# The first MLP product of a graph-attention layer by one level of Strassen's scheme

## The chip, the cores and the metric

The kernel runs on the 8 cores of one Trainium2 chip, each core on its own 16 of the 128 graphs, with no traffic between cores. The metric is the device time in microseconds of the slowest core. Each core has five engines with queues of their own: PE (TensorE, matrix products), DVE (VectorE), ACT (ScalarE), POOL (GpSimd) and SP (here only a queue of DMA issues). Engines meet at semaphores alone: an instruction that waits holds up all that stands behind it in its queue.

## The reference

Per core x is 1024 tokens (16 graphs of 64 nodes) of 512 values. One layer is computed:

```python
nx = layernorm(x, ln1_g, ln1_b); q, k, v = nx@Wq+bq, nx@Wk+bk, nx@Wv+bv      # 8 heads of 64
attn = softmax(where(adj, q@k.T / 8, -1e9)); x = x + (attn@v) @ Wo + bo
nx = layernorm(x, ln2_g, ln2_b)
x = x + gelu(nx @ W1 + b1, exact) @ W2 + b2                                  # W1 512x2048, W2 2048x512
```

## The kernel before

The 1024 tokens are two tiles of 512 (TILES = 2, SL = 4 groups of 128 rows each). Groups of rows are counted 0 to 7; the second normalisation counts them on as 8 to 15 (12 to 15 are tile 1). Every large product is made in float32 precision from parts: an operand is cut into hi and lo (both fp32r), and `three` (L844) issues hi·lo, hi·hi and lo·hi, each a product of 128x128 by 128x512.

A weight is cut in two steps: ACT makes hi (`cut_hi`, L436), POOL makes lo = raw - hi (`cut_lo`, L360). Activations are cut on ACT and DVE: h, the hidden values, by `cut_h` (L716), a cast to h_hi (L727) and a subtraction to h_lo (L729).

Each engine's queue is written out by hand. On PE (from L1025): queries, keys and values of both tiles with the attention of tile 0 between them; then the attention of tile 1 with the hidden chunks 0 to 7 of tile 0 between its steps (L1070 to L1083); then `down` (the second MLP product, L1002) and `hidden` (the first, L973) of both tiles in turn. A hidden chunk is 128 of the 2048 hidden values for the 512 tokens of a tile, four k-chunks by three products; a `down` has twelve products, three into each of four accumulators. `project_out` (L963) is the product with Wo, `turn` (L909) four transposes.

For a group n of tile 1 the second normalisation is a chain: `project_out` on PE, `residual`, `row_stats`, `mean_and_variance` on DVE, `norm_power` (L355, the power -0.5) on POOL, `normalise` on DVE, `turn` on PE, `full_zT` (L442) on ACT. In the kernel before, all of this for tile 1 is written behind the attention, as tile 1's hidden chunks come only after tile 0's. `lo_o` (L701) cuts the attention's result, and `project_out` waits for it. ACT's `stash` (L498) takes a hidden chunk out of its bank, `exps` (L482) is the softmax's exponential, `out_pT` and `out_o` take transposed probabilities and attention results out of PSUM.

Of the kernel before, what the change touches and what calls it, by code (L numbers as in the profile page):

```python
# [65 lines left out]
def build_program():  # L66
# [26 lines left out]
    with ctx:  # L93
# [68 lines left out]
        w2 = [split_weight(f"w2_{c}", w2_slot[c], [P, DIM], w2_slot[c] + 1) for c in range(FC)]  # L162

# [26 lines left out]
        w1_loaded = [sem(f"w1_loaded{g}") for g in range(FC // KC)]  # L190
# [46 lines left out]
        def weight_chunk(k):  # L237
# [11 lines left out]
        V_CHUNK, Q_CHUNK, K_CHUNK, O_CHUNK, W1_CHUNK, W2_CHUNK = 0, KC, 2 * KC, 3 * KC, 4 * KC, 4 * KC + FC  # L249
# [13 lines left out]
        def turned(m):  # L263

            if m % 2 == 0 or SUBS <= m < SUBS + SL:
                return ps_zT[:, :, :]
            return ps_pT[:, :, :] if m < SUBS else ps_pair[:, 1, :].rearrange("p (c t) -> p c t", c=KC)

        def transposed_rows(m):
# [4 lines left out]
            return yT_hi[:, :, cols], yT_lo[:, :, cols], yT_full[:, :, cols]  # L274
# [11 lines left out]
        def _(sp):  # L286
# [61 lines left out]
        def _(pool):  # L348
# [32 lines left out]

            norm_power(0)
# [35 lines left out]
            for k in range(W1_CHUNK + 2 * KC, W1_CHUNK + FC):  # L418
                cut_lo(k)
# [3 lines left out]
            cut_lo(W2_CHUNK)  # L423
            cut_lo(W2_CHUNK + 1)
            for t in range(SL):
                norm_power(SUBS + SL + t)
                cut_lo(W2_CHUNK + 2 + t)
            for c in range(2 + SL, FC):
                cut_lo(W2_CHUNK + c)
# [5 lines left out]
        def _(act):  # L435
# [6 lines left out]
            def full_zT(m):  # L442
# [9 lines left out]
                if m == SUBS + SL:  # L452
                    act.wait_ge(unit_done, HIDDEN0 + FC)
# [43 lines left out]

            def stash(q):  # L498
# [623 lines left out]
```

## Time and profile before

| what | value |
|---|---|
| runs | 305.8, 306.32 and 339.4 us, median 306.32 |
| the profiled execution | 305.96 us, of it the slowest core's span 304.2 us |
| spans of the 8 cores | 302.5 to 304.2 us |
| PE busy | 295.7 us, 97% of the span |
| DVE, ACT, POOL busy | 138.1, 114.2, 104.1 us |
| chain that ended last | 89% PE |

Durations below come from the profiled execution. A row of a timeline begins with its start and its length in us; busy spans of matrix products overlap each other, so the time that one costs is the distance between starts.

### The profile page before, as it was taken

To read this page: it belongs to the slowest core of one execution; us is meant where nothing else is said; L and a number is where in the kernel's file an instruction comes from. 1 tells how busy PE (TensorE), PEld (TensorE's weight loads), DVE (VectorE), ACT (ScalarE), POOL (GpSimd) and SP (SyncE) were. 2 spreads that over 40 slices of the span, in tenths; PEclk is the share of its full clock that TensorE was granted. 3 is DMA by queue.
4 is the path that set the end of the run, shared out by engine and by line. 5 is a ranking of instruction groups with operands and counts; after the bars stand their busy time and mean duration, and the time that the engine had idled before them with its cause. 6 is when DMAs were issued, how large, how long until landed. Compare 5 with 4: busy or idle time off the path is not lost.

```text
span 304.2 us, 5105 instructions; the slowest of 8 cores (302.5 to 304.2 us)
## 1 busy us (share of the span) xinstructions
PE 295.7 (97%) x1789; PEld 240.4 (79%) x1789; DVE 138.1 (45%) x233; ACT 114.2 (38%) x224; POOL 104.1 (34%) x92
## 2 busy tenths in 40 slices
PE   6889999999999999999999999999999999999995
PEld 5668887777887877877888888888888888888883
DVE  3748622666564766643876214443612212122123
ACT  2567379243465753566931221650010010100100
POOL 1516963980052019858698134400000000000000
PEclk9999999999999999999999999999999999999999
DMA  6998000004013081042630000000210000000003
GB/s 169 306 262 277 10 2 1 0 2 140 2 35 107 0 227 51 22 119 71 149 131 0 0 2 0 0 2 0 96 43 2 0 0 0 2 0 0 2 0 139
DMA packets 9736, 18.04 MB, mean 59 GB/s; under 512 B 1000, under 2 KB 1136, under 8 KB 9712
## 3 DMA queue, kind: packets, MB, share of 16 engines
q1 hardware_dynamic: 9696, 17.71, 19.4%
q8 instruction: 15, 0.25, 0.3%
q14 instruction: 9, 0.07, 0.1%
q10 hardware_dynamic: 16, 0.00, 0.0%
HBM read 15.62 MB, written 2.10 MB: 58 GB/s over the span
## 4 chain that ended last, share of the span: by engine, by line
PE 89%; ACT 3%; issue 2%; DVE 2%; DMA 1%; POOL 1%; DVEq 0%; ACTq 0%; POOLq 0%
PE ps_unit L846 17%; PE ps_unit L848 16%; PE ps_unit L847 16%; PE ps_o L846 5%; PE ps_o L848 5%; PE ps_o L847 5%; PE ps_unit L905 3%; PE ps_pair L846 2%; PE ps_pT L846 2%; PE ps_pair L847 2%; PE ps_pair L848 2%; PE ps_pT L848 2%; PE ps_pT L847 2%; ACT zT_full L455 2%; PE ps_unit L989 2%
## 5 line engine op out<-in xcount | busy, mean ns | idle before, releaser
L727 DVE CAST h_hi<-h 128x512 fp32r<-128x512 f32 x32 | 16.2, 507 | 92.6 <-PE ps_o L848 91.0
L514 ACT ACTIVATE h<-ps_unit,cols_sb 128x512 f32<-128x512 f32 x24 | 16.5, 688 | 107.6 <-PE ps_unit L848 101.6
L364 POOL TENSOR_TENSOR w_lo<-w_raw,w_hi 128x512 fp32r<-128x512 f32 x32 | 43.8, 1387 | 38.3 <-ACT w_hi L440 38.1
L846 PE MATMUL ps_unit<-yT_lo,w_hi 128*128 128x512 f32 x120 | 47.6, 397 | 0.0
L848 PE MATMUL ps_unit<-yT_hi,w_lo 128*128 128x512 f32 x120 | 46.8, 390 | 0.0
L847 PE MATMUL ps_unit<-yT_hi,w_hi 128*128 128x512 f32 x120 | 46.7, 390 | 0.0
L729 DVE TENSOR_TENSOR h_lo<-h,h_hi 128x512 fp32r<-128x512 f32 x32 | 25.9, 811 | 3.3
L846 PEld LDWEIGHTS ps_unit<-yT_lo,w_hi 128*128 128x128 f32 x120 | 22.5, 188 | 4.9
L848 PEld LDWEIGHTS ps_unit<-yT_hi,w_lo 128*128 128x128 f32 x120 | 22.5, 188 | 4.8
L847 PEld LDWEIGHTS ps_unit<-yT_hi,w_hi 128*128 128x128 f32 x120 | 22.5, 188 | 4.4
L846 PE MATMUL ps_o<-w_lo,h_hi 128*128 128x512 f32 x64 | 24.9, 389 | 0.0
L848 PE MATMUL ps_o<-w_hi,h_lo 128*128 128x512 f32 x64 | 24.9, 389 | 0.0
L847 PE MATMUL ps_o<-w_hi,h_hi 128*128 128x512 f32 x64 | 24.9, 389 | 0.0
L358 POOL TENSOR_TENSOR rstd<-var_eps,neg_half 128x1 f32<-128x1 f32 x16 | 9.8, 615 | 33.1 <-DVE var_eps L645 33.0
L440 ACT ACTIVATE w_hi<-w_raw 128x512 fp32r<-128x512 f32 x32 | 18.8, 625 | 0.0
L847 PEld LDWEIGHTS ps_o<-w_hi,h_hi 128*128 128x128 f32 x64 | 12.0, 188 | 2.5
L848 PEld LDWEIGHTS ps_o<-w_hi,h_lo 128*128 128x128 f32 x64 | 12.0, 188 | 2.5
L846 PEld LDWEIGHTS ps_o<-w_lo,h_hi 128*128 128x128 f32 x64 | 12.0, 188 | 2.5
L638 DVE BATCH_NORM_STATS2 stats<-rows 128x6 f32<-128x512 f32 x16 | 11.1, 691 | 5.1 <-DMA rows<-x 4.6
L846 PE MATMUL ps_unit<-zT_lo,wk_hi 128*128 128x512 f32 x32 | 13.2, 413 | 0.0
L846 PE MATMUL ps_unit<-zT_lo,wq_hi 128*128 128x512 f32 x32 | 12.8, 400 | 0.2 <-ACT v L472 0.2
L846 PE MATMUL ps_pair<-w_lo,h_hi 128*128 128x512 f32 x32 | 12.8, 400 | 0.0
(123 smaller groups left out, 589.3 us busy)
## 6 DMA issues: line engine op xcount, KB each, us to landing
w_raw<-W SPq DMA_DIRECT2D x16, 256.0 KB, 4.6
w_raw<-W SPq DMA_DIRECT2D x4, 1024.0 KB, 7.2
rows<-x SPq DMA_DIRECT2D x8, 256.0 KB, 8.4
out<-rows SPq DMA_DIRECT2D x8, 256.0 KB, 2.2
wv_raw<-Wv SPq DMA_DIRECT2D x4, 256.0 KB, 6.4
wq_raw<-Wq SPq DMA_DIRECT2D x4, 256.0 KB, 8.7
wk_raw<-Wk SPq DMA_DIRECT2D x4, 256.0 KB, 9.0
wo_raw<-Wo SPq DMA_DIRECT2D x1, 1024.0 KB, 12.8
```

The lines of the kernel that those rows point to most:

```text
L358: pool.tensor_tensor(rstd[:, m, :], var_eps[:, m, :], neg_half[:, :], ALU.pow).then_inc(rstd_ready, 1)
L364: pool.tensor_tensor(lo, raw, hi.bitcast(FP32), ALU.subtract).then_inc(w_ready_pool, 1)
L440: act.activation(hi, raw, ACT.Copy).then_inc(w_hi_ready, 1)
L455: act.activation(full[:, c, :], turned(m)[:, c, :], ACT.Identity, bias=beta_col[:, c:c + 1], scale=g_col[:, c:c + 1]).then_inc(zT_full_rea ...
L514: act.activation(h[:, q % RING, :], ps_unit[BANK["hidden", q]][:, :], ACT.Gelu, bias=b1_col[:, q % FC:q % FC + 1])\
L638: dve.bn_stats(stats[:, m, :], rows[:, m % SUBS, :]).then_inc(stats_ready, 1)
L727: dve.tensor_copy(h_hi[:, q % 2, :], h[:, q % RING, :]).then_inc(h_hi_ready, 1)
L729: dve.tensor_tensor(h_lo[:, q % 2, :], h[:, q % RING, :], h_hi[:, q % 2, :].bitcast(FP32), ALU.subtract)\
L846: pe.matmul(ps, lhs_hi, rhs_lo, start=start, stop=False)
L847: pe.matmul(ps, lhs_hi, rhs_hi, start=False, stop=False)
L848: return pe.matmul(ps, lhs_lo, rhs_hi, start=False, stop=stop)
L905: ins = pe.matmul(ps_unit[t % 2][:, :], (zT_hi, zT_lo)[lhs][0][:, c, own], wv[rhs][:, c, :], start=k == 0, stop=k == len(products) - 1)
```

## The change

Both token tiles and both halves of W1 are made the 2x2 blocks of one product. Tile 0's tokens transposed are B11 (k-chunks 0, 1) and B21 (2, 3), tile 1's B12 and B22. Strassen's scheme in Winograd's form has seven half products instead of eight. P1 and P2 are the two halves of tile 0's hidden chunks 0 to 7 as before, with a copy (`snapshot`, ACT) of the bank between them; each of the other five (p6, p7, p4, p5, p3) has 8 chunks of six matrix products:

- weight sums, POOL (`sums`, per group j, two 128-wide chunks each): S2, S3 for groups 0 to 3, S1, S4 for 4 to 7, three additions a group; then hi on ACT (`left_hi`) and lo on POOL (`left_lo`);
- token sums, DVE (`right_sum`, four operations of 128x256 for each group of rows of tile 1), then hi on ACT (`right_hi`) and lo on DVE (`right_lo`, two operations for each of T2, T3, T4, T1, B22);
- sums of results, DVE, with an operand in PSUM: `u2`, `u3`, `c21`, `c22`, `c12`, one each of a chunk.

So tile 1 is normalised and turned before the MLP begins. PE's order after the attention of tile 1 is now as in the diff below; h is kept for more chunks, the W1 quarters are loaded by 28 DMAs of 256 KB (8 groups) instead of two of 1 MB, and the hidden chunks that have no stash of their own start in the sums.

```diff
@@ gpsimd @@
+            def sums(j):
+                raw = left_raw[j]
+                if j < PAIRS // 2:
+                    pool.wait_ge(left_loaded[j], 48)
+                    add_left(raw[3], raw[0], raw[1], ALU.subtract)
+                    add_left(raw[1], raw[1], raw[2], ALU.add)
+                    pool.wait_ge(left_sums, 3 * j + 2)
+                    add_left(raw[0], raw[1], raw[0], ALU.subtract)
...
+            def left_lo(j):
+                for k, (raw, hi, lo) in enumerate(left_group(j)):
+                    pool.wait_ge(left_hi_ready, left_first(j) + k + 1)
+                    pool.tensor_tensor(lo[:, :, :], raw[:, :, :], hi[:, :, :].bitcast(FP32), ALU.subtract)\
+                        .then_inc(left_ready, 1)
@@ scalar @@
+            snapshot(0)
+            out_pT(SL)
+            snapshot(1)
+            out_o(SL)
             stash(0)
-            out_pT(SL)
-            out_o(SL)
             exps(SL + 1)
...
+            def right_hi(name):
+                act.wait_ge(right_sums, 4 * SL - 1 if name == "T2" else 4 * SL)
+                if name == "T2":
+                    act.wait_ge(unit_done, HIDDEN0 + PAIRS)
+                for k in range(KC // 2):
+                    act.activation(right[name][0][:, k, :], right_raw[name][:, k, :], ACT.Copy)\
+                       .then_inc(right_hi_ready, 1)
...
+            right_hi("T2")
+            gelu(5)
+            right_hi("T3")
+            gelu(6)
+            right_hi("T4")
+            gelu(7)
+            left_hi(1)
+            cut_hi(W2_CHUNK + 8)
+            cut_hi(W2_CHUNK + 9)
+            left_hi(2)
+            gelu(8)
@@ vector @@
+            def right_sum(m):
+                own = slice(m % SL * P, (m % SL + 1) * P)
+                before = 4 * (m - SUBS - SL)
+                dve.wait_ge(zT_full_ready, KC * m)
+                dve.tensor_tensor(B11[:, :, own], B12[:, :, own], B11[:, :, own], ALU.subtract).then_inc(right_sums, 1)
+                dve.tensor_tensor(B12[:, :, own], B22[:, :, own], B12[:, :, own], ALU.subtract).then_inc(right_sums, 1)
+                dve.wait_ge(right_sums, before + 1)
+                dve.tensor_tensor(T2[:, :, own], B22[:, :, own], B11[:, :, own], ALU.subtract).then_inc(right_sums, 1)
+                dve.wait_ge(right_sums, before + 3)
+                dve.tensor_tensor(B21[:, :, own], B21[:, :, own], T2[:, :, own], ALU.subtract).then_inc(right_sums, 1)
+            def u3(c):
+                dve.wait_ge(p7_done, c + 1)
+                dve.wait_ge(u2_ready, c + 1)
+                dve.tensor_tensor(h[:, c, :], early_banks[c % 2][1], snap[:, c, :], ALU.add).then_inc(u3_ready, 1)
@@ tensor @@
+            def first_hidden_pair():
+                for q in range(2):
+                    await_bank(("hidden", q))
...
+            def p4(c):
+                pe.wait_ge(u3_ready, c + 1)
+                mixed(early_banks[c % 2][1], "A22", "T4", c, False).then_inc(p4_done, 1)
...
-            for q in range(FC - STASH):
-                down(q)
-                hidden(STASH + q)
-                if q in (1, 3):
-                    turn(SUBS + SL + q // 2)
...
+            turn(SUBS + SL + 2)
+            down(0)
+            down(1)
+            turn(SUBS + SL + 3)
+            for r in range(2, LEAD):
+                down(r)
+            for c in range(PAIRS):
+                p6(c)
+                p7(c)
+                down(LEAD + c)
+                p4(c)
+            for c in range(2):
+                p5(c)
+                down(FC - 2 + c)
+                p3(c)
+            for c in range(2, PAIRS):
+                p5(c)
+                down(FC - 4 + 2 * c)
+                down(FC - 3 + 2 * c)
+                p3(c)
```

Here PAIRS = 8 and LEAD = 6. In the attention of tile 1 the hidden chunks go by halves: for group t the first halves of chunks 2t and 2t + 1, `attend`, then the second halves and `project_out`. Three places of the queues show what else moved.

VectorE, attention of tile 1, the step of group 5. In the kernel before, from the mask of group 6 to the residual of group 5:

```order
L684 TENSOR_TENSOR probs<-ps_pair,mask 128x2x4x64
L689 TENSOR_REDUCE rowmax<-probs 128x8
L691 TENSOR_TENSOR probs<-probs,rowmax 128x512
L705 TENSOR_TENSOR oT_lo<-ps_o,oT_hi 128x4x64 x2
L695 TENSOR_REDUCE rowsum<-probs 128x8
```

And the same place of the changed kernel, with what each waits for:

```order
L931 TENSOR_TENSOR rows<-ps_unit,rows 128x512 [waits o_done,bo_added]
L855 BN_STATS stats<-rows 128x6 [waits x1_ready]
L860 BN_AGGR moments<-stats 128x2 [waits stats_ready]
L862 TENSOR_SCALAR var_eps<-moments 128x1 [waits moments_ready]
L901 TENSOR_TENSOR probs<-ps_pair,mask 128x2x4x64 [waits s_done]
L906 TENSOR_REDUCE rowmax<-probs 128x8 [waits masked]
L908 TENSOR_TENSOR probs<-probs,rowmax 128x512 [waits rowmax_ready]
L869 TENSOR_SCALAR z<-rows,moments,rstd 128x512 [waits zT_done,rstd_ready]
L922 TENSOR_TENSOR oT_lo<-ps_o,oT_hi 128x4x64 [waits oT_hi_ready] x2
```

The statistics of group 12 and its normalisation, L869, which waits for POOL's power, now stand ahead of the cut of the attention's result, L922.

GpSimd, the changed kernel, from the second half of W1's cuts (w_1_lo, with the value bias v_66 between) on:

```order
L470 TENSOR_TENSOR w_1_lo<-w_1_raw,w_1_hi 128x512 [waits w_hi_ready]
L476 TENSOR_TENSOR v_66<-v_66,bv_row 128x512 [waits unit_out]
L470 TENSOR_TENSOR w_1_lo<-w_1_raw,w_1_hi 128x512 [waits w_hi_ready]
L464 TENSOR_TENSOR rstd<-var_eps,neg_half 128x1 [waits vareps_ready]
L470 TENSOR_TENSOR w_0_lo<-w_0_raw,w_0_hi 128x512 [waits w_hi_ready]
L470 TENSOR_TENSOR w_1_lo<-w_1_raw,w_1_hi 128x512 [waits w_hi_ready]
L464 TENSOR_TENSOR rstd<-var_eps,neg_half 128x1 [waits vareps_ready]
L489 TENSOR_TENSOR left_raw_101<-left_raw_98,left_raw_99 128x512 [waits left_loaded0]
```

The powers (L464) of groups 12 and 13 moved ahead, but the first one still stands behind every cut of W1's first half; in the kernel before fourteen more operations stood between.

VectorE, the changed kernel, while PE is at `down` 2 to 5: the last `right_sum` (L954 to L959) and the cuts (`right_lo` L965, `cut_h` L944 and L946):

```order
L954 TENSOR_TENSOR yT_full<-yT_full 128x2x128 [waits zT_full_ready]
L955 TENSOR_TENSOR yT_full<-yT_full 128x2x128
L957 TENSOR_TENSOR t_raw<-yT_full 128x2x128 [waits right_sums]
L959 TENSOR_TENSOR yT_full<-yT_full,t_raw 128x2x128 [waits right_sums]
L944 CAST h_hi<-h 128x512 [waits h_ready,mlp_done]
L946 TENSOR_TENSOR h_lo<-h,h_hi 128x512 [waits h_hi_ready]
L965 TENSOR_TENSOR T_lo<-t_raw,T_hi 128x512 [waits right_hi_ready] x2
```

In the kernel before the cuts of h for these chunks had only normalisations between them.

## Rows read from the trace of the kernel before

**Rows 1.** Spans and clocks of the cores.

```profile
core 3: 304.2 us, clock 1.000
```

**Rows 2.** The page, parts 1 and 2: busy time, granted clock.

```profile
PE 295.7 (97%) x1789; PEld 240.4 (79%) x1789; DVE 138.1 (45%) x233; ACT 114.2 (38%) x224; POOL 104.1 (34%) x92
...
PEclk9999999999999999999999999999999999999999
```

**Rows 3.** What PE waited for: us in total, times, longest.

```profile
PE ps_unit L1022 <- POOL ident L352: 1.9, 1, 1.9
...
PE ps_unit L846 <- ACT v L472: 0.2, 1, 0.2
```

**Rows 4.** Timeline of ACT: gelu of successive chunks, one down and one hidden apart.

```profile
174.47 0.69 ACT L514 ACTIVATE h<-ps_unit,cols_sb 128x512 f32<-128x512 f32 x1 [4.70 <-PE ps_unit L848]
...
179.91 0.69 ACT L514 ACTIVATE h<-ps_unit,cols_sb 128x512 f32<-128x512 f32 x1 [4.23 <-PE ps_unit L848]
```

**Rows 5.** Chain of waits, first hidden chunk to group 5: start, us, what.

```profile
105.50 2.87 PE ps_unit L989 x12
108.37 0.44 PE ps_pT L942 x4
108.81 0.62 PE ps_pair L933 x32
...
110.33 0.62 PE ps_o L958 x32
...
115.94 0.44 PE ps_pT L942 x4
```

**Rows 6.** Timeline of ACT, attention of tile 1.

```profile
105.60 0.60 ACT L472 ACTIVATE v<-ps_unit 128x512 f32<-128x512 f32 x1
...
112.48 1.14 ACT L440 ACTIVATE w_hi<-w_raw 128x512 fp32r<-128x512 f32 x2
```

**Rows 7.** Timeline of POOL.

```profile
113.24 1.29 POOL L364 TENSOR_TENSOR w_lo<-w_raw,w_hi 128x512 fp32r<-128x512 f32 x1 [12.06 <-ACT w_hi L440]
...
121.63 6.90 POOL L364 TENSOR_TENSOR w_lo<-w_raw,w_hi 128x512 fp32r<-128x512 f32 x5
...
149.79 0.55 POOL L358 TENSOR_TENSOR rstd<-var_eps,neg_half 128x1 f32<-128x1 f32 x1 [2.61 <-DVE var_eps L645]
...
156.28 10.04 POOL L364 TENSOR_TENSOR w_lo<-w_raw,w_hi 128x512 fp32r<-128x512 f32 x7
```

**Rows 8.** Timeline of DVE, 122 to 161 us.

```profile
122.20 0.76 DVE L705 TENSOR_TENSOR oT_lo<-ps_o,oT_hi 128x256 fp32r<-128x256 f32 x2 [1.68 <-ACT oT_hi L494]
...
144.51 1.52 DVE L727 CAST h_hi<-h 128x512 fp32r<-128x512 f32 x1
...
147.66 0.68 DVE L714 TENSOR_TENSOR rows<-ps_unit,rows 128x512 f32<-128x512 f32 x1
...
149.60 0.69 DVE L638 BATCH_NORM_STATS2 stats<-rows 128x6 f32<-128x512 f32 x1
...
154.38 1.52 DVE L652 TENSOR_SCALAR z<-rows,moments,rstd 128x512 f32<-128x512 f32 x1
...
156.34 1.77 DVE L729 TENSOR_TENSOR h_lo<-h,h_hi 128x512 fp32r<-128x512 f32 x1
160.35 0.44 DVE L727 CAST h_hi<-h 128x512 fp32r<-128x512 f32 x1 [2.24 <-PE ps_o L848]
160.90 1.59 DVE L729 TENSOR_TENSOR h_lo<-h,h_hi 128x512 fp32r<-128x512 f32 x1
```

**Rows 9.** Timeline of DVE where POOL had nothing to do.

```profile
177.14 0.43 DVE L727 CAST h_hi<-h 128x512 fp32r<-128x512 f32 x1 [3.76 <-PE ps_o L848]
177.67 0.69 DVE L729 TENSOR_TENSOR h_lo<-h,h_hi 128x512 fp32r<-128x512 f32 x1
...
183.72 0.54 DVE L652 TENSOR_SCALAR z<-rows,moments,rstd 128x512 f32<-128x512 f32 x1
```

**Rows 10.** DMA issues: KB each, median us to landing.

```profile
w_raw<-W SPq DMA_DIRECT2D x4, 1024.0 KB, 7.2
```

More of the change, by code:

```diff
@@ L422, in _ @@
                 add_b2(n)
[L423 to L429, printed above, removed]
+            cut_lo(W2_CHUNK + 12)
+            cut_lo(W2_CHUNK + 13)
+            sums(3)
+            left_lo(3)
+            cut_lo(W2_CHUNK + 14)
+            cut_lo(W2_CHUNK + 15)
+            for j in range(PAIRS // 2, PAIRS):
+                sums(j)
+                left_lo(j)
             for n in range(SL, SUBS):
@@ L853, in await_bank, with await_last_in_bank @@
                     return
-                kind, k = LAST_IN_BANK[step]
+                await_last_in_bank(*LAST_IN_BANK[step])
+            def await_last_in_bank(kind, k):
                 if kind == "unit":
@@ L1002, in down, with products @@
-            def down(q, subs=range(SL)):
-                i, c = q // FC, q % FC
-                pe.wait_ge(h_parts_ready, q + 1)
+            def products(ps, lhs, rhs, first, between=None):
+                for k in range(KC // 2):
+                    if k and between is not None:
+                        between()
+                    ins = three(ps, lhs[0][k], lhs[1][k], rhs[0][k], rhs[1][k], first and k == 0,
+                                k == KC // 2 - 1, adds_on=not first)
+                return ins
@@ new lines, in hidden_half @@
+            def hidden_half(q, half, between=None):
+                if half == 0:
+                    await_bank(("hidden", q))
+                else:
+                    pe.wait_ge(snap_out, q + 1)
+                ks = range(2 * half, 2 * half + 2)
+                if q % KC == 0:
+                    for k in ks:
+                        await_weight(pe, W1_CHUNK + q + k)
+                cols = slice(q % KC * P, (q % KC + 1) * P)
+                weights = [[w1[q // KC][lhs][:, k, cols] for k in ks] for lhs in range(2)]
+                ins = products(ps_unit[BANK["hidden", q]][:, :], weights, [[y[:, k, :] for k in ks] for y in (yT_hi, yT_lo)],
+                               half == 0, between)
+                ins.then_inc((p1_done, unit_done)[half], 1)
@@ new lines, in mixed @@
+            def mixed(ps, lhs_name, rhs_name, c, first):
+                hi, lo, ready = left_of(lhs_name, c)
+                if c % 2 == 0:
+                    pe.wait_ge(left_ready, ready)
+                if c == 0:
+                    pe.wait_ge(right_ready, 2 * RIGHT.index(rhs_name) + 2)
+                cols = slice(c % 2 * P, (c % 2 + 1) * P)
+                weights = [[w[:, k, cols] for k in range(KC // 2)] for w in (hi, lo)]
+                return products(ps, weights, [[y[:, k, :] for k in range(KC // 2)] for y in right[rhs_name]], first)
@@ L1006, in down, with p3 @@
+            def p3(c):
+                pe.wait_ge(c22_ready, c + 1)
+                mixed(late_banks[c % 4], "S4", "B22", c, False).then_inc(p3_done, 1)
+            def down(r, subs=range(SL)):
+                i, k, c = r // FC, r % FC, w2_chunk(r)
+                pe.wait_ge(h_parts_ready, r + 1)
                 if i == 0:
```

451 lines of the change are left out of this document (327 added, 124 removed).

## The prediction

> **What bounds the kernel now.** I began with the cores: all eight within 1.7 us and the clock at 1.000 [rows 1], so one core tells for all. The busy times then say that TensorE is the bound, 97% of the span, while no other engine has half of it [rows 2]. The list of what TensorE waited for closes the matter: its longest wait is 1.9 us, before the first product, and after the first 20 us it waits for nothing longer than 0.2 us [rows 3]. So whatever takes products away shortens the span one for one, as long as TensorE is still fed; and each microsecond that TensorE is made to wait is lost, as there is no slack anywhere from 20 us to the end.
>
> **What goes: 48 products.** The first MLP product had 32 hidden chunks x 4 x 3 = 384 products of 128x512. Now there are seven half products x 8 chunks x 6 = 336. The price of one is read where one `down` and one `hidden` (24 products) lie between two gelus: 179.91 - 174.47 = 5.44 us, 0.227 us each [rows 4]. Gain: 48 x 0.227 = 10.9 us. Six products are 1.36 us, twelve 2.72. The number of transposes, scores and attends stays.
>
> **What comes, and what covers it.** ScalarE gets 8 snapshots, 20 left_hi and 10 right_hi for 8 cuts of W1 and 4 of tokens that go. VectorE gets 16 token sums, 10 right_lo and 40 sums of results, less 4 token cuts; a result sum reads one operand from PSUM, and such an operation takes 0.68 us [rows 8]. In the mixed loop a step of TensorE is 30 products, 6.8 us; VectorE's share is c21, u2, u3 (2.1) and a cut of h, 1.1 alone and 3.1 beside GpSimd (below), 5.2 us; hidden. In the last loop a step is 36 products, 8.2 us, against 1.4 + 2 x 1.1 on VectorE; hidden. GpSimd gets 24 sums and 20 left_lo for 8 cuts: 36 more operations of about 10.04 / 7 = 1.43 us [rows 7], 52 us. It was idle after 194 us, so the sum is covered as a whole; what counts is what stands behind what. The 28 loads of 256 KB stand in SP's queue behind waits that pass in good time (group 0 is released at about 124 us and, judged by 7.2 us for 1 MB [rows 10], is there by 132, when GpSimd comes to it).
>
> **The attention of tile 1.** I followed the queues with the durations of the rows.
>
> (a) The first pair of hidden chunks waits for both banks, and the second is free only when ScalarE has copied unit 23, 105.60 + 0.60 [rows 6], where the first chunk began at about 105.4 before [rows 5]. With what the reordering gives back, the step of group 5 begins at 116.3 instead of 115.94 [rows 5]: **+0.3 us**.
>
> (b) The step of group 5. TensorE needs 0.44 + 0.62 + 24 x 0.227 + 0.62 = 7.1 us [rows 5] to `project_out`(5), so it is there at 123.4. That product waits for lo_o(5), and lo_o(5) now stands behind normalise(12), which waits for GpSimd's power; that stands behind seven operations, four cuts of W1 and three biases. They ran from 113.24 to 121.63 + 6.90 / 5 = 123.0 [rows 7], and they begin 1.1 us later now, since ScalarE takes two snapshots and the exponentials ahead of the cuts that were at 112.48 [rows 6]. Power done at 124.1 + 0.55 = 124.7; the normalisation, beside the cut of W2 that GpSimd takes up at once, 1.52 us [rows 8]; lo_o 0.76 [rows 8]; project_out(5) begins at 127.1. **+3.7 us**; 2.7 if the normalisation takes 0.54 [rows 9]. In groups 6 and 7 the same chain has room: the power of 13 comes at 132.7 and lo_o(6) is done at 137, just when TensorE needs it; tile 1's attention ends at 149.8.
>
> **TensorE waits during down 0 to 5.** Before, hidden chunks stood between these; now only `down`s, 16.3 us, and VectorE has to give in that time seven cuts of h, the residual and statistics of group 15 (149.60 - 147.66 = 1.9 us [rows 8]), a normalisation, two right_sums and six right_lo. A token sum has half the elements of a subtraction of 0.69; no row has one, and I take 0.45, between 0.38 (lo_o's two in 0.76 [rows 8]) and 0.69. Alone that is 7 x 1.1 + 1.9 + 0.5 + 2 x 1.8 + 6 x 0.7 = 18 us: more than the 16.3. And it is not alone. Where GpSimd works through cuts, VectorE's cast takes 1.52 us instead of 0.43, its subtraction 1.59 instead of 0.69, its normalisation 1.52 instead of 0.54 [rows 8, 9]; an operation with an operand in PSUM, right behind, keeps its 0.68 [rows 8]. Each such operation waits for one of GpSimd's 1.29 us. Along the queues, from 149.8:
>
> - down 0 waits for cut 0, behind right_sum(13), whose last parts meet the cuts of W2 chunks 2 and 3 (147.4 to 150.3): 151.7, **+1.4**.
> - down 1 waits for cut 1, behind residual and statistics (2 us): **+0.6**.
> - down 2 waits for normalise(15) and cut 2 beside W2 chunks 4 and 5: **+0.8**.
> - down 3 waits for cut 3, behind right_sum(14) (1.8 us) and beside W2 chunk 6: 163.1, **+1.4**.
> - down 4 waits for cut 4, behind the four parts of right_sum(15). GpSimd is at W2 chunk 7 and the three sums of group 1: 4 x 1.55 + 1.2 = 7.4 us, 170.5, against 165.8 when down 3 ends: **+4.7**.
> - p4(0) waits for u3(0), which stands behind T3's, cut 6's and T4's six operations; GpSimd comes back at 173.8 with left_lo(1), so 0.7 + 5 x 1.7, then u2 and u3: 183.8 against 181.6; with 0.3 for down 6: **+2.5**.
>
> Behind that I find no stall: group 1 to 3 of the weight sums are there 5 us or more before their products, and gelu(8), which stands on ScalarE behind left_hi(2), comes 1 us before down 8 needs it.
>
> **The sum.** Waits: 0.3 + 3.7 + 1.4 + 0.6 + 0.8 + 1.4 + 4.7 + 2.5 = 15.4 us if every such operation meets one of GpSimd's. If none did, only 0.3 + 2.7 + 0.5 + 0.4 = 3.9 would be left (the 0.5 and 0.4 are gelu(0) with its table load and the statistics ahead of cuts 0 and 1). Of the five casts, subtractions and normalisations shown beside GpSimd's cuts four waited and one, the cast at 160.35, took 0.44 [rows 8]; so I take a fifth off the contended part: 15.4 - 0.2 x 11.5 = 13.1. Forecast 305.96 - 10.9 + 13.1 = **308.2 us**, 2.2 over the profiled execution, 1.9 over the median of 306.32 (0.6%).
>
> The Trainium skill has the rule for this in SBUF — State Buffer, "SBUF: two separate sides": the pair of ports that GpSimd and VectorE share is an exclusive lock, held for a whole instruction by whoever starts first, and VectorE needs it with two SBUF inputs or in a two-port mode. By that rule alone no operation would slip through and the sum would be 310.5 us. The trace agrees in kind (1.52 against 0.43, and 0.68 for the PSUM operand), the cast at 160.35 doesn't.
>
> **Rivals.**
>
> *The collisions stay rare.* GpSimd waits for ScalarE's hi parts between its pairs of cuts, and then VectorE runs free. For it: GpSimd's cuts come in pairs, with ScalarE's transposed copies between. Against it: 36 more operations, and in exactly this window. 305.96 - 10.9 + 3.9 = 299.0 us, 296 to 302.
>
> *TensorE's clock falls in the new waits* (the slower side). Two waits, before project_out(5) and down 4, are 3.7 and 4.7 us, where the longest so far is 1.9 [rows 3] and the granted clock was full all along [rows 2]. If the clock went to its lower level, the product or `down` behind each, 2.72 us, would take 5.44: 308.2 + 2 x 2.7 = 313.6 us, and more if other waits follow before it has risen. It decides from the point where a wait is long enough for the chip, which no row here shows; for it speaks that both are about double of anything seen, against it that the waits seen left no mark.
>
> On that the Trainium skill, TensorE: Matmul & The Clock Gate, Part 1, says that the slow clock is the default and that activity releases it. No row here shows a fall.
>
> *GpSimd becomes the pace.* If its operations take 1.7 us throughout, left_hi(2) holds ScalarE so long that gelu(8) and down 8 come late: eight operations from 173.8 on, 8 x 0.3 - 1 = +1.4, and later groups a little: 310 to 312 us.
>
> *The change doesn't save the products.* Counting the 128x512 products in the queues gives 1152 and 1104, so this is out.
>
> **Chances.** The forecast (303 to 313) 0.52; rare collisions 0.24; clock 0.17; GpSimd 0.07. Under 2% a change of this kernel can't well be told from none: 300.2 and 312.4 us are the bounds. Faster: three quarters of the second case and a little of the first, 0.20. Slower: two thirds of the clock, a third of GpSimd's, a seventh of the forecast, 0.22. Within: 0.58. The forecast's own range is 303 to 313; to hold 8 in 10 the range takes in most of the second case's value and the clock's: 298.5 to 315.
>
> **What would show it.** 336 products instead of 384 in the first MLP product, and 0.227 us each. Among TensorE's waits one of 2.5 to 4 us at project_out(5) that ends with lo_o, and behind it GpSimd's power of group 12 after the last cut of W1's first half. Waits at down 0 to 4, the longest at down 4. VectorE's casts and subtractions at 1.5 us while GpSimd works. From p4(0) to the end no wait over 1 us. It would be wrong if the power came before 122 us, if VectorE's operations in the window took 0.4 and 0.7 us, if TensorE's products cost more than 0.227 us behind a wait, or if waits appear in the two loops, which I take for covered.

## The result, and the profile after

The changed kernel takes **311.72 us** (median of four executions, 310.95 to 312.81), the kernel before, timed beside it, 305.97 (median of 305.80, 305.97 and 306.32). Now and then an execution falls into a slower state, here one of the kernel before at 339.4 us; the times below leave these out. The ratio is 1.0189, interval 1.0148 to 1.0229: slower by 1.9%, well clear of the noise, 3.5 us over the forecast of 308.2 and inside its own range of 303 to 313. The profiled execution took 311.96 us, with a span of 310.4.

The cores come first, as in [rows 1].

```profile
core 2: 307.9 us, clock 0.994
...
core 6: 310.4 us, clock 0.972
```

The clock is no longer 1.000, and not the same on all cores. Next parts 1, 2 and 5 of the page, to be read against [rows 2].

```profile
PE 291.0 (94%) x1741; PEld 234.6 (76%) x1741; DVE 197.8 (64%) x295; ACT 128.7 (41%) x250; POOL 158.8 (51%) x128
...
PEclk9699999999999999899999599999999999999999
...
L946 DVE TENSOR_TENSOR h_lo<-h,h_hi 128x512 fp32r<-128x512 f32 x24 | 28.3, 1179 | 2.5
```

TensorE has 1741 instructions, 48 fewer, as the change promised. Its busy time fell by 4.7 us, not by 10.9, so the remaining products took longer; its idle time rose from 304.2 - 295.7 = 8.5 to 310.4 - 291.0 = 19.4 us. A subtraction for h_lo takes 1.18 us on average, against 0.69 alone [rows 9]. The list of TensorE's waits (us in total, times, longest) says whom it waited for; the row for ident belongs to the first 20 us, as do two for z that are left out.

```profile
PE ps_pair L1135 <- DVE h_lo L946: 6.0, 4, 4.6
PE ps_unit L1135 <- DVE oT_lo L922: 2.7, 1, 2.7
PE ps_unit L1372 <- POOL ident L458: 1.9, 1, 1.9
...
PE ps_unit L1284 <- ACT v L623: 1.1, 1, 1.1
PE ps_unit L1135 <- DVE h L976: 1.1, 1, 1.1
```

Where they lie, in the timeline of TensorE on core 6 (start, duration, what; idle time before it in brackets): the last transposes of group 4, then the first hidden pair, project_out(5), down 0, down 2, down 4, p4(0).

```profile
102.62 0.60 PE L1207 MATMUL ps_zT<-ident,z 128*128 128x128 f32 x4
...
107.11 1.17 PE L1284 MATMUL ps_unit<-yT_hi,w_hi 128*128 128x512 f32 x4 [1.14 <-ACT v L623]
...
128.24 0.47 PE L1135 MATMUL ps_unit<-wo_lo,oT_hi 128*128 128x512 f32 x1 [2.75 <-DVE oT_lo L922]
...
129.65 0.63 PE L1137 MATMUL ps_unit<-wo_hi,oT_lo 128*128 128x512 f32 x1
130.07 0.63 PE L1135 MATMUL ps_unit<-wo_lo,oT_hi 128*128 128x512 f32 x1
...
154.87 0.47 PE L1135 MATMUL ps_pair<-w_lo,h_hi 128*128 128x512 f32 x1 [0.92 <-DVE h_lo L946]
...
161.62 0.47 PE L1135 MATMUL ps_pair<-w_lo,h_hi 128*128 128x512 f32 x1 [0.22 <-DVE h_lo L946]
...
171.99 0.77 PE L1135 MATMUL ps_pair<-w_lo,h_hi 128*128 128x512 f32 x1 [4.64 <-DVE h_lo L946]
...
177.39 0.40 PE L1136 MATMUL ps_pair<-w_hi,h_hi 128*128 128x512 f32 x1
...
186.63 0.47 PE L1135 MATMUL ps_unit<-T_lo,left_part 128*128 128x512 f32 x1 [1.10 <-DVE h L976]
```

The starts are to be read: behind the waits of 2.75 and 4.64 us products stand about 0.43 us apart (129.65 to 130.07; behind down 4 each start is 0.43 us from the next up to 176.8), and from 177.39 on they last 0.40 and stand 0.23 apart again. The windows of core 6 show the clock with it (its columns: window, length, busy time of PE, PEld, DVE, ACT, POOL, then the granted clock, DMA share, GB/s).

```profile
168.00:172.00 4.00, 0.01 (x1) 0.04 (x1) 3.90 (x4) 4.00 (x9) 3.04 (x3) 0.78 0.00 0
172.00:176.00 4.00, 4.00 (x10) 3.13 (x11) 3.90 (x5) 2.77 (x6) 3.16 (x2) 0.50 0.00 0
...
190.00:300.00 110.00, 109.74 (x485) 90.55 (x484) 71.81 (x91) 27.36 (x44) 59.47 (x41) 1.00 0.19 56
```

0.50 is the lower level, 1.2 GHz. From 190 us on TensorE is full and at full clock. The cause of the wait at down 4 stands in the timelines of VectorE and GpSimd.

```profile
161.62 0.42 DVE L955 TENSOR_TENSOR yT_full<-yT_full 128x256 f32<-128x256 f32 x1
...
164.29 1.51 DVE L955 TENSOR_TENSOR yT_full<-yT_full 128x256 f32<-128x256 f32 x1
165.72 1.51 DVE L957 TENSOR_TENSOR t_raw<-yT_full 128x256 f32<-128x256 f32 x1
167.34 1.30 DVE L959 TENSOR_TENSOR yT_full<-yT_full,t_raw 128x256 f32<-128x256 f32 x1
168.57 1.49 DVE L944 CAST h_hi<-h 128x512 fp32r<-128x512 f32 x1
170.17 1.57 DVE L946 TENSOR_TENSOR h_lo<-h,h_hi 128x512 fp32r<-128x512 f32 x1
...
184.79 0.68 DVE L971 TENSOR_TENSOR snap<-ps_unit,snap 128x512 f32<-128x512 f32 x1
```

```profile
164.19 2.76 POOL L470 TENSOR_TENSOR w_lo<-w_raw,w_hi 128x512 fp32r<-128x512 f32 x2 [3.90 <-ACT w_hi L593]
166.92 4.27 POOL L489 TENSOR_TENSOR left_raw<-left_raw,left_raw 128x512 f32<-128x512 f32 x3
172.84 4.96 POOL L512 TENSOR_TENSOR left_part<-left_raw,left_part 128x512 fp32r<-128x512 f32 x3 [1.65 <-ACT left_part L681]
```

A token sum takes 0.42 us while GpSimd is idle (161.62) and 1.51 as soon as it works (164.29). VectorE's five operations up to h_lo take 7.4 us, where alone they take 2.4. The operation with a PSUM operand (184.79) keeps its 0.68, as in [rows 8]. The Trainium skill, SBUF — State Buffer, "SBUF: two separate sides", calls that an exclusive lock, held for a whole instruction by whichever of the two starts first. The trace agrees: from 164 to 185 us VectorE begins thirteen casts, sums and subtractions on SBUF alone while GpSimd is at work, and twelve of them take about a microsecond longer than alone. The thirteenth, the cast at 172.86, takes 0.41; it is looked at under e4_fill.

**The time by legs.** One core's timeline compares best with another's from event to event (a leg). The table is worked out from the starts in the timelines of all eight cores of each profiled execution; the end is that of the core's span. z is the last transposes of group 4 (102.62 on core 6), H the first hidden chunk, P5 project_out(5), D0 and D4 down 0 and down 4, p4 is p4(0). Cores of a kernel agree to about 0.3 us unless several values stand there; the number of cores is in brackets.

| us | z to H | H to P5 | P5 to D0 | D0 to D4 | D4 to p4 | p4 to end | z to end |
|---|---|---|---|---|---|---|---|
| before | 3.23 | 18.0 | | | | | 202.0 |
| after | 4.49 | 21.1 | 25.0 (2), 26.3 to 26.6 (6) | 17.1 | 14.65 | 123.8 | 206.1, 207.8 |
| e1_power | 4.49 | 18.2 | 24.9 | 17.15 (4), 16.1 (4) | 14.65 (4), 16.8 (4) | 123.7, 125.3 (2) | 203.1, 204.3, 205.9 |
| e2_nosums | 4.46 | 21.1 | 25.0 (3), 26.5 (5) | 14.3 (6), 14.1 (2) | 11.0, 11.6 (2) | 123.2 | 199.0, 200.4 to 201.2 |
| e3_gate | 4.49 | 21.1 | 25.0 (2), 26.6 (5), 27.9 (1) | 14.3 | 11.0, 12.6 (1) | 124.4 | 200.3, 201.9, 203.4 |
| e4_fill | 4.49 | 21.1 | 25.0 | 17.2 | 15.8 | 123.8, 125.3 (2) | 207.3, 208.9 |
| e5_both | 4.49 | 18.2 | 24.9 | 14.3 (6), 14.1 (2) | 11.0, 12.6 (1) | 123.2 | 196.1, 197.6 |
| e6_tuned | 3.34 | 18.6 | 25.1 | 14.3 (6), 14.1 (2) | 11.0, 12.6 (2) | 123.3 | 195.5, 197.2 |
| e7_table | 4.49 | 21.1 | 25.2 (2), 26.9 (6) | 17.1, 16.1 (1) | 14.65, 16.8 (1) | 123.8 | 206.4, 208.0, 209.2 |
| e8_pair | 3.34 | 18.6 | 24.9 | 14.3 | 11.0 | 123.3 | 195.4 |
| e9_w2gate | 3.34 | 18.6 | 24.9 | 12.3 | 11.3 | 124.5 | 194.9 |

Two things are seen at once. Six cores of the changed kernel lose 1.3 to 1.6 us behind project_out(5), two don't, at the same wait of 2.75 us: that is the clock. And D4 to p4 is 14.65 us on all eight, although the number of products at 0.43 us behind down 4 goes from 7 to 11 and TensorE's wait before p4(0) from 1.0 to 1.9 us: TensorE doesn't set that leg.

### The profile page after: what moved, and what is told of

Same layout as the page of the kernel before. It is cut to its first block, busy times and chain, and to the rows that moved or that the text cites. A ratio compares the mean times of both kernels' runs of the same rounds, so it can differ in the third digit from the quotient of the medians.

```text
span 310.4 us, 5304 instructions; the slowest of 8 cores (307.7 to 310.4 us)
## 1 busy us (share of the span) xinstructions
PE 291.0 (94%) x1741; PEld 234.6 (76%) x1741; DVE 197.8 (64%) x295; ACT 128.7 (41%) x250; POOL 158.8 (51%) x128
## 4 chain that ended last, share of the span: by engine, by line
PE 74%; DVE 8%; issue 7%; ACT 6%; POOL 3%; DMA 1%; DVEq 0%; ACTq 0%; POOLq 0%
PE ps_unit L1135 11%; PE ps_unit L1137 10%; PE ps_unit L1136 10%; PE ps_unit L1194 4%; PE ps_pair L1135 4%; PE ps_o L1135 4%; PE ps_o L1136 4%; PE ps_o L1137 4%; PE ps_pair L1137 4%; PE ps_pair L1136 4%; ACT zT_full L606 2%; PE ps_pT L1137 2%; PE ps_pT L1135 2%; PE ps_pT L1136 2%; DVE h_hi L944 2%
## 5 line engine op out<-in xcount | busy, mean ns | idle before, releaser
L470 POOL TENSOR_TENSOR w_lo<-w_raw,w_hi 128x512 fp32r<-128x512 f32 x24 | 33.0, 1391 | 31.8 <-ACT w_hi L593 31.8
L489 POOL TENSOR_TENSOR left_raw<-left_raw,left_raw 128x512 f32<-128x512 f32 x24 | 35.3, 1479 | 1.7
L512 POOL TENSOR_TENSOR left_part<-left_raw,left_part 128x512 fp32r<-128x512 f32 x20 | 30.0, 1523 | 11.4 <-ACT left_part L681 11.4
L464 POOL TENSOR_TENSOR rstd<-var_eps,neg_half 128x1 f32<-128x1 f32 x16 | 9.5, 598 | 41.1 <-DVE var_eps L862 40.9
L946 DVE TENSOR_TENSOR h_lo<-h,h_hi 128x512 fp32r<-128x512 f32 x24 | 28.3, 1179 | 2.5
L673 ACT ACTIVATE h<-h,cols_sb 128x512 f32<-128x512 f32 x16 | 11.5, 719 | 38.4 <-DVE h L980 36.1
L944 DVE CAST h_hi<-h 128x512 fp32r<-128x512 f32 x24 | 16.8, 701 | 13.6 <-PE ps_o L1137 11.3
L681 ACT ACTIVATE left_part<-left_raw 128x512 fp32r<-128x512 f32 x20 | 11.6, 622 | 22.7 <-POOL left_raw L489 22.7
L673 ACT ACTIVATE snap<-snap,cols_sb 128x512 f32<-128x512 f32 x8 | 5.8, 721 | 32.1 <-DVE snap L988 32.1
L1135 PE MATMUL ps_pair<-w_lo,h_hi 128*128 128x512 f32 x32 | 13.1, 411 | 6.1 <-DVE h_lo L946 6.0
L1135 PE MATMUL ps_unit<-wo_lo,oT_hi 128*128 128x512 f32 x32 | 13.1, 410 | 2.8 <-DVE oT_lo L922 2.7
L884 DVE TENSOR_TENSOR zT_lo<-zT_full,zT_hi 128x512 fp32r<-128x512 f32 x8 | 5.5, 692 | 15.7 <-ACT zT_hi L615 15.7
L869 DVE TENSOR_SCALAR z<-rows,moments,rstd 128x512 f32<-128x512 f32 x12 | 11.1, 922 | 6.5 <-POOL rstd L464 6.5
L606 ACT ACTIVATE yT_full<-ps_zT,cols_sb 128x128 f32<-128x128 f32 x32 | 12.0, 460 | 6.2 <-PE ps_zT L1207 6.2
L1136 PEld LDWEIGHTS ps_o<-w_hi,h_hi 128*128 128x128 f32 x64 | 12.3, 192 | 2.7
L1137 PEld LDWEIGHTS ps_o<-w_hi,h_lo 128*128 128x128 f32 x64 | 12.3, 192 | 2.7
L1135 PEld LDWEIGHTS ps_o<-w_lo,h_hi 128*128 128x128 f32 x64 | 12.3, 192 | 2.6
```

The lines of the kernel that those rows point to most:

```text
L470: pool.tensor_tensor(lo, raw, hi.bitcast(FP32), ALU.subtract).then_inc(w_ready_pool, 1)
L489: pool.tensor_tensor(out[:, :, :], a[:, :, :], b[:, :, :], sign).then_inc(left_sums, 1)
L512: pool.tensor_tensor(lo[:, :, :], raw[:, :, :], hi[:, :, :].bitcast(FP32), ALU.subtract)\
L606: act.activation(full[:, c, :], turned(m)[:, c, :], ACT.Identity, bias=beta_col[:, c:c + 1], scale=g_col[:, c:c + 1]).then_inc(zT_full_rea ...
L673: ins = act.activation(h_rows(r), h_rows(r), ACT.Gelu, bias=b1_col[:, c:c + 1])
L681: act.activation(hi[:, :, :], raw[:, :, :], ACT.Copy).then_inc(left_hi_ready, 1)
```

## The experiments

The theory: the new time is VectorE waiting for GpSimd, at two places (normalise(12) behind the power; token sums and cuts behind the weight sums), and on top the clock's fall. Rivals: it is the clock alone; or the number of operations, wherever they stand.

**e1_power**: the power of group 12 after the second of GpSimd's four pairs.

```diff
                 if k < SL - 1:
                     add_bv(SL + 1 + k)
-            norm_power(SUBS + SL)
+                if k == 1:
+                    norm_power(SUBS + SL)
```

> One line moved on GpSimd: the power of group 12 stands after the second cut of W1's second 512 columns instead of after the fourth. Theory (queue order): the 2.7 us that project_out of group 5 waits for lo_o end, and with them the eight slow products behind (0.43 instead of 0.23 us, 1.6 us): 311.7 - 4.2 = 307.5 us, clock 1.00 between 117 and 132 us. Rival (the wait only changes its releaser: mask, shift and the contended normalisation of group 12 on VectorE are as late as the power): at most 1 us, 310.7 or more.

Measured 307.5 us, 1.0033 [1.0021, 1.0045]. The wait for oT_lo is gone and P5 comes 2.9 us earlier; the fall behind it is gone on all cores (25.0 or 26.6 became 24.9). So this edit alone shows one wait and its clock, 4.5 us; 4.2 were measured. On the slowest core, core 7, something came in its place:

```profile
182.72 0.47 PE L1136 MATMUL ps_unit<-T_lo,left_part 128*128 128x512 f32 x1 [1.91 <-POOL left_part L512]
```

On four cores the operations of VectorE and GpSimd interlock differently. GpSimd's pair of W2 cuts starts a tenth of a microsecond later against the token sums of group 15: level with the second sum (159.26 and 159.25 on core 7), where on the other four cores it starts inside the first (158.96, the second sum at 159.04, on core 1). The second sum then keeps its 0.42 us, and down 4 comes 1.05 us earlier. But behind it a pair of T cuts takes 2.37 us instead of 1.28 and the next cast of h 1.51 instead of 0.41, so p4(0) stands 2.15 further behind down 4: 1.1 lost. The profile puts that wait down to GpSimd's left_part, which came last by a little; VectorE's u3(0) is 2.1 us later by itself. Two of the four lose another 1.6 behind it. What shifts GpSimd by that tenth isn't shown.

**e2_nosums**: the 24 weight sums left out, each replaced by a tiny memset on the same semaphore. The kernel then multiplies by parts of W1 that are not the sums, so its output is not the layer's; it serves for the time alone.

> GpSimd's 24 weight sums are left out (three tiny memsets of a group signal in their place, a fourth quarter of W1 is loaded where a sum lay), its 20 left_lo stay; so the weights of five of the seven half products are not the sums. Theory (shared port): right_sum of group 15 meets no sum any more, three of its parts take 0.42 instead of 1.3 to 1.5 us, so down 4 waits about 1.5 instead of 4.6 us and TensorE's clock does not fall behind it (2.3 us): 311.7 - 3.1 - 2.3 = 306.3 us. Rival (VectorE's own list of 18 us is what counts, GpSimd's part in it is small): down 4 still waits 3.5 us or more, 310.5 us or more.

Measured 305.0 us, 0.9963 [0.9943, 0.9982]. D0 to D4 gets 2.8 us shorter, D4 to p4 3.7, the loops 0.6: 7.1 us between cores without a fall at project_out(5) (206.1 to 199.0). The wait at project_out(5), which has no weight sum before it, stays, and so does its clock. As waits and slow products behind down 4 went together here, the rival "clock alone" is left to e4_fill.

**e3_gate**: all the work stays, but GpSimd holds group 1's sums until VectorE has done group 15's token sums and the first T cuts.

```diff
+            pool.wait_ge(right_ready, 6)
             sums(1)
             left_lo(1)
...
-            pool.wait_ge(b2_loaded, 16)
-            for n in range(SL):
-                add_b2(n)
             cut_lo(W2_CHUNK + 12)
             cut_lo(W2_CHUNK + 13)
             sums(3)
             left_lo(3)
+            pool.wait_ge(b2_loaded, 16)
+            for n in range(SL):
+                add_b2(n)
...
+            gelu(8)
             left_hi(2)
-            gelu(8)
```

> GpSimd does all its work, but starts the weight sums of group 1 only when VectorE has cut T4 (a wait for right_ready 6); gelu(8) stands ahead of left_hi(2) on ScalarE, and the four b2 additions of tile 0 behind group 3. Theory (shared port): from 167 to 185 us VectorE's casts and subtractions take 0.4 and 0.7 us, down 4 waits under 1 us, p4(0) not at all, no slow clock there: 311.7 - 3.8 - 1.1 - 2.3 = 304.5 us, and group 1 is ready 3 us before p6(2). Rival (GpSimd is the pace): the 10 us that it loses come back as waits at p6(2), p6(4) or p6(6), 309 us or more.

Measured 307.20 us, 1.0032 [1.0013, 1.0051]: 4.5 us gained, not 7.2. The legs D0 to D4 and D4 to p4 fell by 2.8 and 3.65, as if the sums weren't there, so it is their place and not their number. What remained of the wait at down 4 came from the last W2 cuts: two token sums still meet them. The rest of the difference to 7.2 is a new wait, 0.6 us behind p4(0), and the fall at project_out(5), which this edit doesn't touch and which on the slowest core, core 3, began with the first product and cost 1.3 us more than in the changed kernel.

```profile
164.85 1.51 DVE L956 TENSOR_TENSOR yT_full<-yT_full 128x256 f32<-128x256 f32 x1
166.29 1.51 DVE L958 TENSOR_TENSOR t_raw<-yT_full 128x256 f32<-128x256 f32 x1
167.90 0.43 DVE L960 TENSOR_TENSOR yT_full<-yT_full,t_raw 128x256 f32<-128x256 f32 x1
168.25 0.42 DVE L945 CAST h_hi<-h 128x512 fp32r<-128x512 f32 x1
168.77 0.69 DVE L947 TENSOR_TENSOR h_lo<-h,h_hi 128x512 fp32r<-128x512 f32 x1
```

```profile
169.72 0.47 PE L1136 MATMUL ps_pair<-w_lo,h_hi 128*128 128x512 f32 x1 [1.81 <-DVE h_lo L947]
...
245.87 0.47 PE L1136 MATMUL ps_pair<-w_lo,h_hi 128*128 128x512 f32 x1 [1.09 <-DVE h_lo L947]
```

The wait at 245.87 is the held sums of a later group: left_hi(5) stands ahead of gelu(16) on ScalarE.

**e4_fill**: identity products into a free bank, 12 before project_out(5) and 22 before down 4, so that TensorE isn't idle while it waits.

```diff
+                if t == 1:
+                    pe.wait_ge(zT_full_ready, KC * (SUBS + SL - 1))
+                    fill(zT_bank, 12)
                 project_out(n)
...
+                if r == 4:
+                    pe.wait_ge(stash_out, PAIRS)
+                    fill(ps_unit[0], 22)
                 down(r)
```

> Nothing of the change is moved; TensorE gets 12 small products of the identity into a free bank ahead of project_out of group 5 and 22 ahead of down 4, where it waits 2.7 and 4.6 us. Theory (clock): the waits end where they ended, but the granted clock stays at 1.00 behind both, so the slow products (8 and 12, 0.43 instead of 0.23 us) cost 1.6 and 2.3 us less: 307.8 us. Rival (the products behind a wait are slow for another reason, or the small products lengthen the waits as much as they save): 311.5 us.

Measured 312.44 us, 1.0213 [1.0174, 1.0252], 4.6 us above what I expected. The windows and waits of core 6:

```profile
106.00:160.00 54.00, 52.47 (x452) 41.92 (x453) 35.78 (x67) 31.82 (x65) 28.05 (x23) 1.00 0.34 87
160.00:184.00 24.00, 21.14 (x114) 17.36 (x112) 23.48 (x20) 10.39 (x21) 19.59 (x14) 1.00 0.18 59
184.00:188.00 4.00, 2.63 (x7) 2.07 (x8) 2.79 (x4) 0.67 (x2) 4.00 (x3) 0.70 0.02 4
```

```profile
173.80 0.47 PE L1135 MATMUL ps_pair<-w_lo,h_hi 128*128 128x512 f32 x1 [1.34 <-DVE h_lo L946]
...
185.37 0.58 PE L1135 MATMUL ps_unit<-T_lo,left_part 128*128 128x512 f32 x1 [2.08 <-POOL left_part L512]
```

Both falls of the changed kernel are gone. P5 to D0 is 25.0 on every core, so the first gives its 1.6 us back wherever there was one. The second gives nothing: VectorE, 23.48 of 24 us busy, sets when p4(0) can begin, so fast products only lengthen the waits before it. p4(0) even comes 1.1 us later, and on two cores the clock falls there, 1.6 us. The 1.1 us is a single cast of h, first in the changed kernel, then here, core 6 both times, with the operation of GpSimd that it meets.

```profile
172.84 1.58 POOL L512 TENSOR_TENSOR left_part<-left_raw,left_part 128x512 fp32r<-128x512 f32 x1 [1.65 <-ACT left_part L681]
172.86 0.41 DVE L944 CAST h_hi<-h 128x512 fp32r<-128x512 f32 x1
```

```profile
170.28 1.30 POOL L512 TENSOR_TENSOR left_part<-left_raw,left_part 128x512 fp32r<-128x512 f32 x1 [1.64 <-ACT left_part L681]
170.32 1.54 DVE L944 CAST h_hi<-h 128x512 fp32r<-128x512 f32 x1
```

The two begin 0.02 us apart in the first case and 0.04 in the second. Where the cast is quick, GpSimd's operation takes 1.58 us instead of 1.30: then it is GpSimd that is held up. Which of them came first is read from that, as the starts are too close to tell. On three cores (0, 1 and 5) the identity products themselves ended about a microsecond after the cut that down 4 needs. So this run alone doesn't price the second fall; together with the eight cores of the changed kernel it does (7 to 11 slow products, and the same 14.65 us): the slow products behind down 4, 2.3 us of them on core 6, cost the changed kernel nothing. The rival "clock alone" falls: with the clock held up at both places, the time is no shorter.

**e7_table**: gelu's table loaded one group earlier, gelu(0) ahead of the hi cuts of W2 chunks 2 and 3.

```diff
+                if t == SL - 2:
+                    act.activation(table_probe[:, :], neg_half[:, :], ACT.Gelu)
                 if t == SL - 1:
+                    gelu(0)
                     cut_hi(W2_CHUNK + 2)
                     cut_hi(W2_CHUNK + 3)
-                    gelu(0)
```

> The change with the gelu table alone moved forward (the probe in the step of group 6, gelu(0) ahead of two cuts of W2). VectorE waited 2.4 us for gelu(0). Theory (VectorE's list is the path from 153 to 187 us): its whole chain comes 1.5 to 2.3 us earlier and p4(0) with it: 309.8 us. Rival (GpSimd or TensorE sets that stretch): no gain, 311.5 us.

Measured 312.80 us, 1.0205 [1.0182, 1.0228], no gain: the theory's 309.8 was wrong. The cut of h comes earlier, and now meets GpSimd's cuts of W2 (core 4).

```profile
152.16 1.53 DVE L946 CAST h_hi<-h 128x512 fp32r<-128x512 f32 x1
153.79 1.58 DVE L948 TENSOR_TENSOR h_lo<-h,h_hi 128x512 fp32r<-128x512 f32 x1
```

```profile
151.89 2.93 POOL L470 TENSOR_TENSOR w_lo<-w_raw,w_hi 128x512 fp32r<-128x512 f32 x2 [4.03 <-ACT w_hi L593]
```

In the changed kernel that cut ran from 153.36 in 0.43 and 0.69 us, right behind GpSimd's pair.

**e5_both**: e1 and e3, with left_hi(5) to left_hi(7) one gelu later.

> Both cures in one: the power of group 12 two cuts earlier, the weight sums of group 1 behind the cut of T4; besides, left_hi(5) to left_hi(7) stand one gelu later on ScalarE, since in the run with the late sums alone left_hi(5) held gelu(16) and TensorE waited 1.1 us for a cut of h at 245 us. Theory (two waits of separate cause): the gains add up, 311.7 - 4.2 - 4.5 - 1 = 302.0 us. Rival (one queue behind both, VectorE's list in the window of down 0 to 5, takes back what the first cure gives): 305 us or more.

Measured 300.77 us, 0.9821 [0.9796, 0.9846], 1.2 us below the 302.0 of the theory: 10.95 us less than the changed kernel, more than the 4.2 and 4.5 of the two alone. The legs say why. Between cores without a fall or the other interlock the gains add up: 3.0 (206.1 to 203.1), 5.8 (to 200.3), and 1.2 from the later left_hi (p4 to end 124.4 to 123.2) make 10.0, which is 206.1 to 196.1. The rest is what each edit alone had left on the slowest core: the fall at project_out(5) in e3, the interlock and the fall behind it in e1. One core still shows 12.6 from D4 to p4, a fall behind a wait of 1.8 us, and there, with VectorE no longer the path, it costs its 1.6.

**e6_tuned** (e5 with e7's edit and the wait for each bank of the first pair just ahead of its product), **e8_pair** (e5 with the bank waits alone), **e9_w2gate** (e8, and GpSimd's last two W2 cuts behind group 15's first right_ready).

```diff
-                for q in range(2):
-                    await_bank(("hidden", q))
...
                     for q in range(2):
+                        if lhs == rhs:
+                            await_bank(("hidden", q))
```

```diff
-            for c in range(4, 8):
+            for c in range(4, 6):
                 cut_lo(W2_CHUNK + c)
+            pool.wait_ge(right_ready, 2)
+            for c in range(6, 8):
+                cut_lo(W2_CHUNK + c)
             pool.wait_ge(right_ready, 6)
```

> The kernel with both cures, and two edits more: the table of gelu is loaded by a probe in the step of group 6 and gelu(0) stands ahead of two cuts of W2 on ScalarE, so that VectorE starts its list in the window of down 0 to 5 about 2 us earlier; and the first pair of hidden chunks waits for its second bank only when it needs it (0.5 us). Theory (VectorE's list sets the window, whatever starts it earlier counts): 302.0 - 1.5 - 0.5 = 300.0 us, 2% below the kernel before. Rival (behind the cures the window is held by the chain of group 15, not by the list): 301.5 us.

> Both cures and the later wait of the first pair for its second bank, without the moved gelu table. Theory (the moved table only brings the cut of h 0 into GpSimd's cuts of W2 chunks 2 and 3, as the run with the table alone showed, and gives nothing): as good as with the table, 300.3 us or 0.3 less. Rival (the table did help a little once the other waits were gone): 301 us or more.

> The same, and GpSimd cuts W2 chunks 6 and 7 only when VectorE has cut T2, so that they no longer meet the token sums of group 15 (two parts of 1.51 us in place of 0.42), which hold cut 4 and down 4 (1.8 us). Theory (the collision just there is on the path, the same two collisions later fall into VectorE's 1.6 us of idle time before u2): 300.3 - 1.8 = 298.5 us. Rival (VectorE's list is full to the end of the window, a collision costs the same wherever it stands): 300.3 us.

Measured 300.29 (0.9807 [0.9781, 0.9834]), 300.69 (0.9813 [0.9780, 0.9847]) and **299.60 us (0.9772 [0.9744, 0.9800])**, 1.1 us above the 298.5 expected of e9. The medians of the first two aren't told from e5; the legs show 0.7 us for the bank waits (1.15 at H, of which 0.4 returns before P5). The moved table of e6 gives nothing here either (P5 to D0 is 25.1 in e6, 24.9 in e8). In e9 the token sums are free of collisions, the wait at down 4 is gone and D0 to D4 is 12.3:

```profile
159.32 0.42 DVE L961 TENSOR_TENSOR yT_full<-yT_full 128x256 f32<-128x256 f32 x1
159.66 0.42 DVE L963 TENSOR_TENSOR t_raw<-yT_full 128x256 f32<-128x256 f32 x1
...
163.38 1.61 DVE L952 TENSOR_TENSOR h_lo<-h,h_hi 128x512 fp32r<-128x512 f32 x1
```

Of the 2 us gained there 1.5 is given back: collisions move to 163.38, and the later weight groups bring a wait of 1.1 us in the mixed loop. e9 is 6.8 us faster than the kernel before (306.4) and is the best version here.

## Why the prediction came out as it did

- **The products: right.** 1741 instead of 1789 instructions, 0.23 us each at full clock, and 109.74 of 110 us busy in the loops behind p4(0). "No wait over 1 us" held behind p4(0): the longest was 0.3.
- **(a) The first pair: mis-sized.** I gave 0.3 us; z to H grew by 1.26, with 1.14 of wait for ScalarE's copy. Taken with (b), P5 came 4.4 us later than before against 4.0 forecast.
- **(b) project_out(5): right.** H to P5 grew by 3.1 (forecast 3.7). The cause named, power behind the W1 cuts and the normalisation at 1.52 us, was shown by e1.
- **Down 0 to 4: the right place for the big wait, the wrong one for the small ones.** Waits of 0.9, 0, 0.2, 0 and 4.64 us against 1.4, 0.6, 0.8, 1.4 and 4.7. The agreement at down 4 is in part luck: I had four sums beside GpSimd and a free cut of h, 7.4 us; it was three sums and a contended cut, 7.8 us from 163.96, while down 3 ended later too. At down 0 VectorE waited 2.37 us for ScalarE's gelu(0), no collision. At down 1 to 3, 0.2 us came instead of 2.8: GpSimd waited 3.90 us for ScalarE's hi part before 164.19, and the token sums of group 14 and the cut behind them ran free. That is what the rival "the collisions stay rare" had said, true for this stretch alone.
- **p4(0): 2.5 forecast, 3.65 lost** (14.65 against 11.0 where the collisions are gone), though its wait reads only 1.1 on core 6: the rest lies in slow products under VectorE's chain.
- **The sum of the waits: 13.1 us forecast, 15.0 lost.** From z to the end the two cores without a fall at project_out(5) need 4.1 us more than before, so 10.9 + 4.1 = 15.0 us were lost, of which 14.1 are placed: 1.26 at the first pair, 3.1 at project_out(5), 0.9 at down 0, 4.9 from there to down 4, 3.65 to p4(0), 0.3 behind it. The rest isn't placed. Without the discount I had 15.4. **The step that failed is the discount of a fifth**, 2.3 us, taken because one cast in five slipped through [rows 8]. Where VectorE met GpSimd on the way to down 4 and p4(0) one operation in thirteen was quick; what I had too much lay elsewhere, in whole groups of operations that met nothing. That 15.4 comes so near to 15.0 is luck: the terms for down 0 to 3 were 3.1 us too high, those for the first pair and p4(0) 2.1 too low. Measured, without the clock and the core's late start (below), the time is 311.96 - 1.6 - 0.5 = 309.9, against 310.5 for the sum without discount.
- **The clock: a rival at 0.17 that came true in half.** It fell behind both waits that I named. I priced it at 2.7 twice; the first cost 1.3 to 1.6 us on six cores of eight and nothing on two, since it came a few products late, the second cost nothing (D4 to p4 the same on all cores; e4).
- **The 3.5 us over the forecast.** 308.2 + 2.3 (discount) - 0.4 (15.0 for 15.4) + 1.6 (clock) + 0.5 (core 6 reached z at 102.62, the slowest core before at 102.15; its clock was low between 8 and 16 us, ahead of all that the change touches) = 312.2, against 311.96 profiled; 0.2 of the difference is the time around the span.
- GpSimd as the pace: not seen; no wait of the loops named it. The waits at p4(0) that name its left_part (e1, e4, one core of e7) stand where VectorE's own chain had grown by as much.
- "By that rule alone no operation would slip through", I wrote of the lock. It doesn't follow from "whoever starts first": a cast that gets in ahead of GpSimd's next operation is free, and GpSimd waits. The pairs of rows under e4_fill fit this, and so does the cast at 160.35 of [rows 8], which fell on the seam between two cuts of GpSimd's: the first, from 159.22, took 1.29 us, the second, from 160.47, 1.47.

Open: what shifts GpSimd by the tenth of a microsecond that decides a collision one way on four cores of e1 and the other way on four.

## What to carry to other kernels

Moving sums to an idle engine is not free when its operations and those of the engine that feeds the bound hold each other up. In the window where the critical cuts stand, ask first whether GpSimd is at work at that moment or waits itself; then count every operation of VectorE that meets one of GpSimd's at about 1.5 us, the length it had here, without discount. Then place GpSimd's work by a semaphore behind the critical operations. Here that, with one power moved ahead and some smaller changes of order, turned 1.9% slower into 2.3% faster with all the work kept. And when a wait and slow products follow one another, ask by legs from event to event which of them the end depends on, before the clock is blamed or fed.

## What the runs showed of the hardware

- A wait of 2.75 us at project_out(5) was followed by five to eight products 0.43 us apart (1.2 GHz) and the slow transposes behind them on six cores, by none on the other two. Core 2 and core 6 in one window each:

```profile
128.00:136.00 8.00, 8.00 (x98) 6.37 (x97) 5.63 (x10) 3.63 (x9) 3.27 (x3) 1.00 0.45 126
```

```profile
128.00:136.00 8.00, 7.76 (x60) 6.18 (x61) 4.06 (x9) 1.99 (x5) 1.26 (x3) 0.79 0.25 70
```

- Waits of 1.8 to 2.1 us were followed by a fall on single cores (e1, e4, e5), others of that length were not; each such fall on the path cost 1.6 us. With identity products in the gap there was no fall (e4). The Trainium skill, TensorE: Matmul & The Clock Gate, Part 1, has the slow clock as the default and activity as what lifts it; the rows agree in that the low clock stood behind idle time and went again while TensorE worked.
- VectorE beside GpSimd's 128x512 operation: 128x256 sums 1.51 instead of 0.42, cast 1.49 to 1.53 instead of 0.43, subtraction 1.57 to 1.61 instead of 0.69; with a PSUM operand 0.68 either way. The small ones lose the most, 1.1 us against 0.9. GpSimd's operation is held up in its turn where a cast slips in (1.58 instead of 1.30). A reduction isn't held up; this one ran beside GpSimd's sums of 135.69 to 140.11, and takes 0.68 alone (102.22):

```profile
135.77 0.69 DVE L906 TENSOR_REDUCE rowmax<-probs 128x8 f32<-128x512 f32 x1
```
